# A mixture-of-experts block: expert tiles' rows transposed two tiles ahead, and a part of the weights loaded later

### Which function is being tuned?

```python
def _moe(x, w, sel, gate_proj, up_proj, down_proj):          # x: 2048 tokens x 512
    cw = (one_hot(sel, 16) * w[..., None]).sum(1)
    def body(acc, inp):
        g, u, d, we = inp                                    # g, u: 256 x 512, d: 512 x 256
        y = silu(x @ g.T) * (x @ u.T) @ d.T
        return acc + we[:, None] * y, None
    out, _ = lax.scan(body, zeros_like(x), (gate_proj, up_proj, down_proj, cw.T))
    return out
...
out = _moe(x, w, sel, gate_proj, up_proj, down_proj)
shared = silu(x @ shared_gate.T) * (x @ shared_up.T) @ shared_down.T
return (out + shared).reshape(B, S, H)
```

### Which lines change?

Rows are transposed and copied two tiles ahead instead of one, and loaded three ahead by ScalarE, after the copy; the first four tiles' rows are loaded before the first tile. Five experts' gate and up weights are loaded during the attention, six during the shared tiles, and six during the routed tiles, interleaved with the down weights; each of these loads waits for the one before it, and TensorE waits in each routed tile for its own expert's load. The staging of the split moves to the arena's last three parts. The rows' routing weight is copied by VectorE one tile ahead (`weight`), so that a row buffer is free earlier.

```diff
-        EARLY = 4
-        SPLIT = 3
+        EARLY = 5
+        SPLIT = NX + 1 - 3
...
             def load_expert(e):
+                if e:
+                    sp.wait_ge(experts_in, 16 * e)
                 sp.dma_start(gu[:, bass.ds(e, 1)].rearrange("p a h c n -> p (a h) (c n)"),
...
                 sp.wait_ge(gT_ps, t.at(-3))
-                sp.wait_ge(h_ready, t.at(-3))
                 sp.dma_start(xg[:, q].bitcast(I32), xs_dram[bass.ds(at, P), :]).then_inc(rows_in[q], 16)
...
-                    for t in range(2):
+                    for t in range(4):
                         load_rows(Tile(None, t))
...
-                if t.below(TB - 2):
-                    load_rows(t.plus(2))
+                if t.below(TB - 4):
+                    load_rows(t.plus(4))
...
-            APART = NX - EARLY - SPLIT
-            for t in range(1, 1 + APART):
+            for t in range(1, TB - 1):
                 shared_step(Tile(None, t))
-                load_expert(t + EARLY + SPLIT - 1)
-            for n in range(NH - 2, NH):
-                store_half(n)
-            for j in range(2):
-                sp.wait_ge(halves_out[j], 16 * (NX + 1))
-            for t in range(1 + APART, TB + 1):
-                shared_step(Tile(None, t))
-                if t - 1 - APART < SPLIT:
-                    load_expert(EARLY + t - 1 - APART)
-                elif t - 1 - APART == SPLIT:
-                    load_expert(NX)
+                if t % 2 and t <= 11:
+                    load_expert(EARLY + t // 2)
+                if t == 10:
+                    for n in range(NH - 2, NH):
+                        store_half(n)
...
-            load_rows(Tile(None, TB))
-            load_rows(Tile(None, TB + 1))
+            for t in range(TB, TB + 2):
+                load_rows(Tile(None, t))
+            for t in range(TB - 1, TB + 1):
+                shared_step(Tile(None, t))
+                load_rows(Tile(None, t + 3))
+            for j in range(2):
+                sp.wait_ge(halves_out[j], 16 * (NX + 1))
             load_down(1)
             store_result(Tile(None, TB - 2))
-            load_rows(Tile(None, TB + 2))
             load_down(2)
             store_result(Tile(None, TB - 1))
-            load_rows(Tile(None, TB + 3))
-            for e in range(3, NX + 1):
+            load_down(3)
+            for e in range(EARLY + 6, NX + 1):
+                load_expert(e)
+                if e - EARLY - 2 <= NX:
+                    load_down(e - EARLY - 2)
+            for e in range(NX - EARLY - 1, NX + 1):
                 load_down(e)
...
                 if t.is_(TB):
                     pe.wait_ge(ids_ready, 1)
-                    pe.wait_ge(experts_in, 16 * (NX + 1))
                 e = None if t.shared() else pe.value_load(expert_id[0:1, bass.ds(t.at(-TB), 1)], min_val=0, max_val=NX)
+                if e is not None:
+                    pe.wait_ge(experts_in, e * 16 + 16)
                 pe.wait_ge(gT_sb, t.at(1))
...
                 gate_up(t, e, range(EC - 1, EC)).then_inc(gu_ps, 1)
-                if not t.is_(NT - 1):
-                    gather_T(t.plus(1))
+                if not t.is_(NT - 2) and not t.is_(NT - 1):
+                    gather_T(t.plus(2))
...
-            pe.wait_ge(experts_in, 16 * EARLY)
+            pe.wait_ge(experts_in, 16)
             gather_T(Tile(None, 0))
+            gather_T(Tile(None, 1))
...
-                act.wait_ge(numbers, t.at(-1 - TB))
+                act.wait_ge(numbers, t.at(-3 - TB))
...
-                if not t.below(TB + 2) and not t.is_(NT - 2) and not t.is_(NT - 1):
-                    load_rows(t.plus(2))
-                if not t.is_(NT - 1):
-                    copy_T(t.plus(1))
+                if not t.is_(NT - 2) and not t.is_(NT - 1):
+                    copy_T(t.plus(2))
+                if not t.below(TB + 1) and not (t.r is None and t.lo >= NT - 3):
+                    load_rows(t.plus(3))
...
-                if not t.shared():
-                    e = dve.value_load(expert_id[0:1, bass.ds(t.at(-TB), 1)], min_val=1, max_val=NX)
                 dve.wait_ge(silu_done, t.at(1))
...
-                    dve.tensor_scalar(hsc[:, k, 3:4], hsc[:, k, 1:2], back, xg[:, t.quarter, bass.ds(e + E, 1)], ALU.mult, ALU.mult)
+                    dve.tensor_scalar(hsc[:, k, 3:4], hsc[:, k, 1:2], back, wr[:, k:k + 1], ALU.mult, ALU.mult)
...
+            def weight(t):
+
+                e = dve.value_load(expert_id[0:1, bass.ds(t.at(-TB), 1)], min_val=1, max_val=NX)
+                dve.wait_ge(rows_in[t.quarter], t.rounds() * 16)
+                dve.tensor_scalar(wr[:, t.par:t.par + 1], xg[:, t.quarter, bass.ds(e + E, 1)], 1.0, None, ALU.mult)
...
             def step(t):
                 hidden(t)
+                if not t.below(TB - 1) and not t.is_(NT - 1):
+                    weight(t.plus(1))
```

More of the change, by code:

```diff
@@ L146, in build @@
         arena = sb("arena", [P, (NX + 1) * EW])
-        EARLY = 4
-        SPLIT = 3
-        stage = arena[:, EARLY * EW:EARLY * EW + 2 * HC * E].rearrange("p (j n) -> p j n", j=2)
-        halves = arena[:, EARLY * EW + 2 * HC * E:EARLY * EW + 4 * HC * E].bitcast(F16).rearrange(
+        EARLY = 5
+        SPLIT = NX + 1 - 3
+        stage = arena[:, SPLIT * EW:SPLIT * EW + 2 * HC * E].rearrange("p (j n) -> p j n", j=2)
+        halves = arena[:, SPLIT * EW + 2 * HC * E:SPLIT * EW + 4 * HC * E].bitcast(F16).rearrange(
             "p (j h n) -> p j h n", j=2, h=2)
-        top = [(EARLY + SPLIT) * EW]
+        top = [EARLY * EW]
         def over(shape):
@@ L158, in over @@
             top[0] += n
-            assert top[0] <= (NX + 1) * EW
+            assert top[0] <= SPLIT * EW
             return a.rearrange("p (a b) -> p a b", a=shape[0]) if len(shape) == 2 else a
@@ L236, in build @@
         yy = sm("yy", [P, 2, E])
+        wr = sm("wr", [P, 2])
         sidx = sm("sidx", [P, 4], I32)
-        sm("gap2", [P, 1096])
+        sm("gap2", [P, 1088])
         wd = sm("wd", [P, RING, 2, FC, E], F16)
@@ L819, in step @@
                 act.activation(sg[:, k], bank[2 + k][:, 0:FF], ACT.Silu, scale=1.0 / (XS * WS)).then_inc(silu_done, 1)
-                if not t.below(TB + 2) and not t.is_(NT - 2) and not t.is_(NT - 1):
-                    load_rows(t.plus(2))
-                if not t.is_(NT - 1):
-                    copy_T(t.plus(1))
+                if not t.is_(NT - 2) and not t.is_(NT - 1):
+                    copy_T(t.plus(2))
+                if not t.below(TB + 1) and not (t.r is None and t.lo >= NT - 3):
+                    load_rows(t.plus(3))
             act.wait_ge(xn16_ready, B)
             copy_T(Tile(None, 0))
+            copy_T(Tile(None, 1))
             all_tiles(act, step, lambda t: split_next(B, t - 5) if 5 <= t < 9 else None)
```

### What does the profiler show before the change?

The page is one execution under the profiler, slowest core; times in us unless marked ns, Lnnn a source line. Parts: engine busy times, 40 slices in busy tenths (PEclk is TensorE's granted clock), DMA queues, the critical chain, the costliest instruction groups (busy, mean ns, idle before and its releaser), DMA issues.

```text
span 1270.8 us, 21537 instructions
## 1 busy us (share of the span) xinstructions
PE 1001.9 (79%) x5650; PEld 476.7 (38%) x5651; DVE 770.6 (61%) x1569; ACT 516.5 (41%) x951; POOL 389.4 (31%) x509
## 2 busy tenths in 40 slices
PE   5956799576997569976678686888888888888884
PEld 2422245122443224442135333444444444443442
DVE  2867678676695876858845854354454554544452
ACT  2366433745146561364634242233333333333331
POOL 0035300448003482014740460123323323232322
PEclk9967899777997779967696898899999999999998
DMA  8015480237501368104655898555454555674453
GB/s 313 1 50 171 162 284 1 81 127 268 194 0 50 124 230 330 65 0 149 225 192 204 319 375 290 148 100 106 96 112 91 116 112 106 134 155 99 97 101 51
DMA packets 70674, 185.08 MB, mean 146 GB/s; under 512 B 8416, under 2 KB 9440, under 8 KB 69216
## 3 DMA queue, kind: packets, MB, share of 16 engines
q1 hardware_dynamic: 41760, 121.28, 27.2%
q0 software_dynamic: 17920, 42.65, 17.2%
q10 hardware_dynamic: 10944, 20.59, 5.1%
HBM read 97.93 MB, written 86.56 MB: 145 GB/s over the span
## 4 chain that ended last, share of the span: by engine, by line
PE 42%; issue 14%; DVE 10%; POOL 9%; DMA 9%; ACT 9%; ACTq 4%; DVEq 2%; SPq 1%; POOLq 0%
PE bank L600 15%; PE bank L470 11%; POOL s_p L857 7%; PE bank L563 5%; ACT xgT L803 4%; DMA out<-yy,sidx 3%; PE bank L551 2%; POOL xs_scratch L845 2%; DMA x1r<-x_scratch 2%; PE bank L625 2%; ACTq L808 2%; ACTq L810 2%; PE bank L487 2%; DVE qkn L1077 2%; DMA xg<-xs_scratch 1%
## 5 line engine op out<-in xcount | busy, mean ns | idle before, releaser
L600 PE MATMUL bank<-arena,xgT 128*128 (+1 forms) x1152 | 287.1, 387 | 41.4 <-ACT xgT L803 37.0
L857 POOL TENSOR_TENSOR s_p<-s_p,c_causal 128x128 f32<-128x128 f32 x256 | 161.5, 658 | 422.4 <-DVE s_p L1129 418.2
L551 PE MATMUL bank<-s_p,vtok 128*32 128x128 f32 (+3 forms) x512 | 121.2, 593 | 100.2 <-POOL s_p L857 52.0
L600 PEld LDWEIGHTS bank<-arena,xgT 128*128 128x128 f16 x1152 | 109.1, 99 | 174.4 <-issue 85.8
L470 PE MATMUL bank<-arena 128*128 128x512 f32 x384 | 169.2, 599 | 1.6 <-issue 1.6
L796 ACT ACTIVATE hT<-bank 128x512 f16<-128x512 f16 x96 | 57.3, 597 | 277.5 <-PE bank L610 277.5
L625 PE MATMUL bank<-wd,hT 128*128 (+1 forms) x576 | 147.5, 394 | 20.9 <-issue 15.5
L1267 DVE TENSOR_TENSOR hh<-sg,bank 128x256 f32<-128x256 f32 x96 | 40.4, 421 | 196.6 <-ACT sg L819 196.2
L753 ACT ACTIVATE arena<-bank 128x512 f32<-128x512 f32 (+3 forms) x256 | 97.7, 436 | 106.6 <-PE bank L537 80.1
L803 ACT ACTIVATE xgT<-bank 128x1024 f16<-128x1024 f16 x96 | 98.2, 1023 | 90.7 <-PE bank L591 66.7
L878 POOL DMA_INDIRECT out<-yy,sidx x80 | 125.1, 1563 | 18.7 <-issue 18.2
(11 more groups left out here) (151 smaller groups left out, 1280.9 us busy)
## 6 DMA issues: line engine op xcount, KB each, us to landing
arena<-w_experts SPq DMA_DIRECT2D x34, 768.0 KB, 6.0
w_scratch<-arena SPq DMA_DIRECT2D x34, 768.0 KB, 4.5
xg<-xs_scratch ACTq DMA_DIRECT2D x76, 264.5 KB, 3.6
arena<-w_scratch SPq DMA_DIRECT2D x17, 1024.0 KB
wd<-w_scratch SPq DMA_DIRECT2D x17, 512.0 KB, 4.4
xin<-x SPq DMA_DIRECT2D x5, 1024.0 KB, 9.1
xs_scratch<-spare SPq DMA_DIRECT2D x16, 264.5 KB, 6.4
arena<-x SPq DMA_DIRECT2D x4, 1024.0 KB, 6.2
```

What stands on the lines that cost most here:

```text
L551: mm = pe.matmul(bank[6 + n][r, P * kb:N], w, s_p4[:, (i - 1) % 2, j, 0:N - P * kb], start=(kb == 0), stop=(kb == MB - 1), skip_group_chec ...
L600: mm = pe.matmul(bank[2 + k][:], xgT[:, k, xh * EC + c, :], w, start=(c == 0 and xh + wh == 0), stop=(c == EC - 1 and xh == 1))
L857: pool.tensor_tensor(d, d, C["causal"][:], ALU.mult).then_inc(p4_masked, 1)
```

### How fast was the old version?

| | |
|---|---|
| time, median of 3 runs (lowest to highest) | 1269.61 us (1267.87 to 1273.79) |
| profiled execution: time, span of its trace | 1272.52 us, 1270.8 us |
| TensorE (PE) busy | 1001.9 us, 79% |
| VectorE (DVE) busy | 770.6 us, 61% |
| ScalarE (ACT) busy | 516.5 us, 41% |
| GpSimd (POOL) busy | 389.4 us, 31% |
| DMA moved | 185.08 MB, mean 146 GB/s |
| chain that ended last | PE 42%, issue 14%, DVE 10%, POOL 9%, DMA 9%, ACT 9% |

### What was expected?

The prediction took waits for rows behind weight loads, then TensorE and the hand-over to it, as the bound. Gains of 36 + 12.6 = 48.6 us and a few more gave 1269.6 - 50 = about 1219 us, 8 in 10 between 1197 and 1245 us.

### Faster or slower?

New time over old: 1.011, so slower.

The changed kernel takes 1285.02 us (median of 12 runs, 1273.11 to 1289.87), against 1269.39 us for the kernel before in runs beside it: a ratio of 1.011, 95% interval 1.0081 to 1.0138. It is slower by 1.1%; 1219 us were forecast.

A forecast was written before the change was run, and what follows sets the result against it.

The forecast's parts named there:

- Two waits of the shared stage, 12.6 us: Shared tiles: TensorE's waits for tile rows during weight loads, 7.30 us and 5.33 us, taken as gone, 12.6 us.
- Transposing two tiles ahead takes the copy off the path: Routed tiles: TensorE's 29.6 us wait for ScalarE's copy of the next tile's transposed rows would go.
- I take half of the 1.05 us as won, 0.5 us for about 72 tiles: Routed tiles, 5.60 us each, exceed shared tiles by 1.05 us; winning half gives 36 us.
- What stays is the sequencer: Routed tiles: TensorE's register reads for expert and slot, plus a new register wait, remain; 13.6 us before the down projection.
- The way to the other side: Copy's wait becomes sequencer wait, moved loads slow row loads and scatters by 19 us: about 1282 us; slower 0.06.
- are paced by scatters: Last tiles, 6.6 us each: scatters that wait for one another, not TensorE, set the pace; no gain.

### Why was the prediction wrong?

**The main cause.** The change moved transposes and row loads ahead by one tile each, so the distance between them stayed one tile: ScalarE loads tile t+3 in the step in which TensorE transposes t+2, and the next step wants it. It also put the load behind the copy: it goes out 1.70 us after the transposes begin, in the median from 860 to 1200 us, where it was 1.19 us. So each step holds a chain: transposes, copy, issue of the next row load, its flight, the next transposes with the register reads behind them. From issue to landing the flight took 3.5 us in the median. With the load put back ahead of the copy alone the kernel took 1269.6 us, as the kernel before: that place of the load is what made the change a loss. What the shared tiles gained was then still lost in the routed tiles. Loading rows four tiles ahead instead of three, with nothing else changed, took the kernel from 1285.0 to 1220.0 us, and a routed tile from 5.94 to 5.01 us. That is the cause of the slow routed tiles, shown by one edit alone; transposing one tile ahead again, which also gives the rows a step more, took it to 1214.7 us.

**Why the profile hid it.** TensorE's wait for rows is only 5.8 us from 860 to 1200 us. The idle time is listed as "issue" behind it, 22.4 us of it just ahead of the down projection. Two register reads and the wait for the down weights stand between the transposes and that projection, and the first of these reads began within 0.25 us of the rows' landing in 50 of 56 steps, though the transposes themselves began at the landing in only 13: TensorE's sequencer stood at the rows while the array still worked on earlier matmuls. From the landing to the first weights of the down projection it took 1.75 us at least. With rows loaded a step earlier the read began 1.7 to 4.8 us after the landing, in the 16 steps that the trace tells, and the projection mostly within 0.2 us of the transposes. With every register read and register wait removed the same rows show as 44.0 us of waiting, and the kernel takes 1242.0 us.

The kernel before shows the same sign, which the prediction had not read: there the register read began within 0.25 us of the landing in 56 of 60 steps. That the chain set its pace too was not tested in it, but the changed kernel with transposes one tile ahead, as there, and rows loaded three ahead took 5.00 us a tile in place of its 5.60 us.

The Trainium skill, "Perfetto Trace Analysis", section "DMA Instruction — HWDGE (DVE, Sync)", says that the data movement of such an instruction is not in its profiled window. The trace agrees: the record of a load is 0.34 us long, its rows landed 4.1 us after its start.

**Point by point.**

- Two waits of the shared stage, 12.6 us, were taken as gone: nearly right. The waits of 7.30 us, and of 5.33 us before the first routed tile, went, but one of 6.96 us came before the transposes of the fifth routed tile, for ScalarE's first row load, which took 8.1 us to land. By TensorE's count of instructions the kernel was 12 us ahead at 795 us and about 8 us at 830 us.
- "Transposing two tiles ahead takes the copy off the path": true of the copy, whose 29.6 us left the list of waits. The step that failed is the next one, "I take half of the 1.05 us as won, 0.5 us for about 72 tiles": it priced the copy without asking what stands behind it, and put the row load of the routed tiles at nothing. There the row load was issued later and no further ahead of its use, and a tile became 0.2 to 0.3 us longer (5.60 to 5.94 us, then 5.75 to 5.98), up to 0.16 us of it by the late weights and the new wait (below). With the load four ahead a tile was 0.59 us shorter than in the kernel before and the time 1220 us. That this meets the forecast of 1219 us is luck: with the transposes one tile ahead, the copy ahead of the load and rows loaded three ahead, a tile took 5.00 us and no wait for the copy was left, so the gain came from the rows, and the second tile of lead for the transposes was not needed.
- "What stays is the sequencer": its 13.6 us ahead of the down projection were read as its own work, but in that kernel too its register reads began when the rows landed; with rows loaded four ahead 3.9 us of "issue" were left there from 860 to 1200 us. Whether the sequencer makes what remains (5.01 us against 4.55 us in shared tiles) is not shown. The new wait against a register was worth 3 us alone in the kernel before, and 8 us, within the scatter of the runs, in the changed one with all weights early.
- The way to the other side, late weights that slow row loads and scatters, gave nearly the right time (about 1282 us), but is the smaller part at most: with all weights early and no register wait the kernel still took 1285.0 us, though its tiles were 0.16 us shorter (5.78 us), since the shared stage then gave its gain back. Late weights do slow row loads: three of the four flights above 5 us between 860 and 1200 us were issued while a load of gate and up weights was under way. How the 0.16 us divide between this and the register wait was not separated.
- That the last tiles "are paced by scatters": not tested.

### What carries over to other kernels?

Count, for each prefetch, the steps between the instruction that issues it and the one that uses it, in the order of both engines' programs; if producer and consumer move ahead by the same number, the lead is what it was, and an issue moved behind other work shortens it. When an in-order engine shows "issue" time behind a wait that itself looks short, the wait may be what took its head start away: see whether its register reads start when the awaited data land, then take the wait's cause away alone and see whether both go.

### What did the runs show of the hardware that was not expected?

- Two register reads and a wait ahead of six matmuls on TensorE cost 1.28 us when the sequencer had been held just before, and mostly 0 to 0.2 us when it had not. Each register load took 0.30 us in the median.
- A register read behind transposes that waited for a DMA began in the median 0.06 us after the landing, also where the transposes themselves began up to 1.2 us later, since the array was still busy.
- Moving those reads in between matmuls of the same step changed the time by 6 us only, as the step was bounded elsewhere; 34.1 us of "issue" then stood among the gate and up matmuls, where it had been 14.3 us.
- A wait against a register that is always met cost 3 us over 80 tiles (interval 0 to 6 us) when it was added alone to the kernel before.
